# A two-layer attention kernel on eight cores: loads counted by consumer, square roots on ScalarE, weight groups and row biases on GpSimd

## The chip, the cores and the metric

The kernel runs on the eight cores of one Trainium2 chip. Each core has a TensorE (PE, with its weight loads as PEld), a VectorE (DVE), a ScalarE (ACT), a GpSimd (POOL) and a SyncE (SP), each with its own instruction stream; semaphores order them. Every core computes its own 256 of the 2048 rows of x. The metric is the device time in microseconds of the slowest core.

## The reference

x has 2048 rows of 256 features; `ctx` has as many. There are two layers, each an attention and a feed-forward, each added to x, with the attention and the first feed-forward behind a layer norm.

```
x += attention0(layernorm(x), ctx)     # 16 heads of 16; q, k, v rounded to int8 steps; every row
                                       # looks at all 2048 keys; probabilities rounded to 255 steps
x += ffn0(layernorm(x))                # xq = round(rmsnorm(x, g) * 127/max|.|); ternary w1, w2, w3
                                       # h = silu(xq1 @ w1) * (xq2 @ w2); out = round(rmsnorm(h, g3)..) @ w3
x += attention1(layernorm(x), ctx)     # latent attention: kv_c = ctx @ W_kvc (64 wide), q_c = x @ W_dq
                                       # (96 wide), rope part, 16 heads of 128, a mask from the token index
x += ffn1(layernorm(x))                # per group of 64 weights: scale = mean|w|,
                                       # w_hat = clip(round(w / scale), -1, 1) * scale in bf16
                                       # h = silu(gate) * up; out = rms_norm(h) @ w_proj
```

A rounding to int8 needs the row's largest magnitude, a step (at least a floor), and the row divided by the step. Dividing by the root of a mean square before such a rounding changes only the step's floor and the level that is multiplied back.

## The kernel before

Every core holds its 256 rows as NT = 2 tiles of 128 rows. The program has four stages, each with one hand-ordered instruction list per engine, and a barrier between stages.

`l0_keys_values` makes the norm, queries, keys and values (until 74.9 us of the profiled span). `l0_attention` (74.9 to 188.7) runs N0 = 32 steps, one for each head and tile: TensorE makes 2048 scores (`score`), VectorE scales them in two halves from PSUM to SBUF and keeps each half's least value (`scale`, L992), VectorE joins the two into the exponential's bias (`row_bias`, L997), ScalarE takes the exponential into 8 bits (L1021), TensorE turns pairs of bytes (`turn`, L948), VectorE or ScalarE moves them (L912, L914), GpSimd spreads them to bf16 (L1060) and TensorE weighs the values (`weigh`, L962). Beside that, GpSimd casts the ternary weights of the first feed-forward (at steps 8, 12 and 16), adds a bias to x (step 4) and makes the second attention's mask (step 20). The class `L1Prepare` loads what the second attention's keys need; TensorE's `compress` (L782) stands in step 3.

`l0_project_ffn` (188.7 to 253.5) projects the attended rows, folds weight pairs of the second attention (`move_folded` on ScalarE), and runs the first feed-forward: VectorE takes mean and mean square, the reciprocal root by a bit trick and three Newton rounds (`rsqrt`, L110 to L115, pairs of 128x1 instructions), and the rounding to int8; ScalarE does Silu (L1157) and the sum of squares of h; VectorE takes the largest |h| (L1237), the root of the mean square by the same Newton rounds, and the steps; then h is rounded (L1178, L1247), turned and projected.

`l1_attention_ffn` (253.5 to 310.7) is the second attention and feed-forward. Its six weight groups of 128 x 1024 go through GpSimd: quotient (L646), cast to int8 (L647), then ScalarE's sign (L653), then GpSimd's scale (L661), minus w (L662), plus w (L663); TensorE turns a made group (`turn_groups`) and ScalarE moves it (`move_groups`). EARLY_GROUPS = 4 are made in the stage before. In this stage VectorE and GpSimd share the softmax's subtraction (L1521, L1620) and division (L1532, L1627); `gate_up` (L1691) and `turn_h` (L1701) are TensorE's products of the feed-forward.

All eight loads of `L1Prepare.load` raise one semaphore, and its three readers wait for all:

```
get(k.w_dq[:], k.ins["L1_xattn_W_dq"].rearrange("(b p) n -> p b n", p=P))
...
def compress(self, pe):
    pe.wait_ge(self.loaded, self.n_loads * DMA)
```

Of the kernel before, what the change touches and what calls it, by code (L numbers as in the profile page):

```python
# [24 lines left out]
P = 128  # L25
# [125 lines left out]
def layernorm_scale(k, vec, norm, shift=True):  # L151
# [7 lines left out]
    if norm["rms_eps"] is None:  # L159
        link(vec.tensor_scalar(var[:, cols], mv[:, cols, 1], 1e-5, None, ALU.add))  # L160
    else:
        link(vec.tensor_scalar(var[:, cols], mv[:, cols, 1], 1e-5, norm["rms_eps"], ALU.add, ALU.mult))
        link(vec.tensor_tensor(var[:, cols], var[:, cols], mv[:, cols, 1], ALU.add))
    rsqrt(vec, link, k.rstd[:, cols], var[:, cols], norm["tmp"][:, cols])
    if shift:
        vec.scalar_tensor_tensor(k.shift[:, cols], mv[:, cols, 0], -1.0, k.rstd[:, cols], ALU.mult, ALU.mult).then_inc(norm["ready"], 1)


def start(k):
# [8 lines left out]
    k.unused = k.sb("unused", [P, 1])  # L178
    k.wp = k.sb("wp", [P, KB, D])
# [31 lines left out]
NW = 3  # L211


def l0_keys_values(k):
# [77 lines left out]
    with nc.Block() as block:  # L292
# [394 lines left out]
def l1_begin(k):  # L687
# [4 lines left out]
    k.g_q8 = k.sb_later("g_q8", [P, 2, NGR, GROUP], I8)  # L692
    k.g_hat = k.sb_later("g_hat", [P, 2, NGR, GROUP], BF16)
# [1150 lines left out]
```

## Time and profile before

| | us |
| --- | --- |
| median of three runs | 308.02 |
| the runs | 305.74, 308.67, 308.02 |
| profiled execution, span of the slowest core (core 3) | 310.7 |
| spans of the other cores | 297.3 to 305.4 |
| busy on core 3: PE, DVE, ACT, POOL | 216.6, 248.0, 168.6, 162.3 |

The profile is one execution. Its span is that of core 3, whose instructions the timelines below show unless another core is named; the stages meet at barriers, so the windows by stage cut it cleanly. Its own time is 310.7, against the runs' 308.02.

### The profile page before, as it was taken

How to read it: one execution, taken by the hardware profiler on the slowest of the kernel's cores; microseconds unless marked ns; L12 is line 12 of the kernel's file. 1: busy time of each engine (PE TensorE's matmuls, PEld its weight loads, DVE VectorE, ACT ScalarE, POOL GpSimd, SP SyncE). 2: the span in 40 equal slices, each digit the busy share in tenths (PEclk: the TensorE clock that was granted, in tenths of full speed). 3: DMA queues.
4: the chain of work that ended last, by engine and by line, in shares of the span. 5: the costliest groups of instructions: out<-in, count | busy, mean ns of one | idle time of the engine just before them, and what ended most of it. 6: DMA issues, size and time to landing. Idle time of an engine off the chain costs nothing. (4 is left out here: it accounts for less than half of the span.)

```text
span 310.7 us, 4939 instructions; the slowest of 8 cores (297.3 to 310.7 us)
## 1 busy us (share of the span) xinstructions
PE 216.6 (70%) x1903; PEld 146.0 (47%) x1903; DVE 248.0 (80%) x465; ACT 168.6 (54%) x196; POOL 162.3 (52%) x105
## 2 busy tenths in 40 slices
PE   0675989857507878787877698921710889979996
PEld 0552665554104554444544465700200668957565
DVE  0469989996903999999999968899799885693785
ACT  1106729777722999999999953401730334355510
POOL 6004845532121678688897666995097039475000
PEclk9999988876655677868888855885765799999999
DMA  5999300001999600000000003000000000000001
GB/s 108 116 284 319 70 1 0 2 0 10 156 239 265 217 17 2 2 0 2 2 0 2 3 1 103 0 0 0 0 0 0 3 0 2 2 2 0 0 2 35
DMA packets 9975, 15.29 MB, mean 49 GB/s; under 512 B 1472, under 2 KB 7424, under 8 KB 9728
## 3 DMA queue, kind: packets, MB, share of 16 engines
q1 hardware_dynamic: 7616, 13.41, 17.0%
q0 software_dynamic: 2336, 1.57, 3.8%
q8 instruction: 15, 0.25, 0.3%
q14 instruction: 8, 0.07, 0.1%
HBM read 16.29 MB, written 0.26 MB: 53 GB/s over the span
## 5 line engine op out<-in xcount | busy, mean ns | idle before, releaser
L992 DVE TENSOR_SCALAR_CACHE_REDUCE neg_scores<-ps_s,neg_q_step 128x1024 f32<-128x1024 f32 x64 | 80.3, 1278 | 15.9 <-PE ps_s L938 15.4
L1060 POOL TENSOR_SCALAR probsT<-words 128x2048 bf16<-128x2048 uint8 x31 | 58.7, 1897 | 36.0 <-ACT words L914 24.7
L1021 ACT ACTIVATE probs<-neg_scores,exp_bias 128x2048 uint8<-128x2048 f32 x32 | 63.8, 1996 | 3.2 <-DVE exp_bias L997 3.2
L938 PE MATMUL ps_s<-kT,qT 128*128 128x512 bf16 x128 | 47.9, 469 | 3.1 <-DVE neg_scores L992 2.0
L948 PE MATMUL ps_w<-ident,probs 128*128 128x128 bf16 x244 | 23.7, 255 | 16.7 <-DVE words L912 12.5
L948 PEld LDWEIGHTS ps_w<-ident,probs 128*128 128x128 bf16 x244 | 19.3, 115 | 31.3 <-issue 28.6
L914 ACT ACTIVATE words<-ps_w 128x1024 uint16<-128x1024 uint16 x20 | 20.4, 1018 | 16.6 <-PE ps_w L948 16.6
L327 PE MATMUL ps_k<-w_qkv,condT 128*128 128x256 f32 x64 | 17.0, 426 | 12.1 <-DMA condT<-in_condT 9.6
L495 POOL TENSOR_TENSOR rest<-kf,parts 128x1024 f32<-128x1024 f32 x4 | 8.5, 2128 | 29.0 <-ACT parts L421 29.0
L962 PEld LDWEIGHTS ps_o<-v_int,probsT 128*128 128x128 bf16 x512 | 18.2, 100 | 11.5 <-issue 8.0
L646 POOL TENSOR_TENSOR g_hat<-g_w,g_inv 128x1024 bf16<-128x1024 bf16 x6 | 11.4, 1901 | 19.0 <-POOLq L1136 14.2
L327 PEld LDWEIGHTS ps_k<-w_qkv,condT 128*128 128x128 f32 x64 | 13.4, 216 | 15.3 <-issue 11.9
L962 PE MATMUL ps_o<-v_int,probsT 128*128 128x16 bf16 x512 | 18.1, 171 | 1.8 <-POOL probsT L1060 1.1
L354 PE MATMUL ps_v<-condT,w_qkv 128*128 128x512 f32 x32 | 16.6, 669 | 2.5 <-DVE q L517 1.8
L661 POOL TENSOR_TENSOR g_hat<-g_hat,g_scale 128x1024 bf16<-128x1024 bf16 x6 | 11.4, 1900 | 12.1 <-ACT g_hat L653 12.0
L662 POOL TENSOR_TENSOR g_hat<-g_hat,g_w 128x1024 bf16<-128x1024 bf16 x6 | 13.9, 2319 | 0.5
L938 PEld LDWEIGHTS ps_s<-kT,qT 128*128 128x128 bf16 x128 | 10.4, 108 | 7.2 <-DVE neg_scores L992 4.3
L374 PE MATMUL ps_t<-ident,parts 128*128 128x128 bf16 x128 | 10.0, 247 | 5.3 <-DVE kT L553 2.6
L663 POOL TENSOR_TENSOR g_w<-g_w,g_hat 128x1024 bf16<-128x1024 bf16 x6 | 13.0, 2175 | 0.5
L497 POOL TENSOR_TENSOR parts<-rest,parts 128x1024 bf16<-128x1024 f32 x4 | 9.7, 2424 | 5.8 <-ACT parts L425 5.8
L374 PEld LDWEIGHTS ps_t<-ident,parts 128*128 128x128 bf16 x128 | 9.1, 112 | 6.9 <-issue 4.9
L140 DVE BATCH_NORM_STATS2 stats_ln<-x 128x6 f32<-128x256 f32 x8 | 3.3, 425 | 10.6 <-DMA x<-in_x 10.4
(274 smaller groups left out, 517.3 us busy)
## 6 DMA issues: line engine op xcount, KB each, us to landing
condT<-in_condT SPq DMA_DIRECT2D x4, 512.0 KB, 10.4
w_o<-in_W_oH SPq DMA_DIRECT2D x1, 2048.0 KB, 23.2
w<-in_L_ffn_w1T SPq DMA_DIRECT2D x1, 1024.0 KB, 11.1
w<-in_L_ffn_w2T SPq DMA_DIRECT2D x1, 1024.0 KB, 13.0
w<-in_L_ffn_w3T SPq DMA_DIRECT2D x1, 1024.0 KB, 17.4
g_w<-in_L_ffn_w_gate_up POOLq DMA_DIRECT2D x1, 1024.0 KB, 22.3
uqT<-in_W_uqT SPq DMA_DIRECT2D x1, 768.0 KB, 11.1
wqr<-in_W_qr_twice SPq DMA_DIRECT2D x1, 768.0 KB, 19.9
```

The source lines that it names most:

```text
L327: last = pe.matmul(ps_k[:, i, :], condT[:, b, tok], w[:, b, D:2 * D], start=(b == 0), stop=(b == KB - 1))
L354: last = pe.matmul(ps_v[n % 2][:], w[:, b, 2 * D + c * P:2 * D + (c + 1) * P], condT[:, b, j * 512:(j + 1) * 512], start=(b == 0), stop=(b ...
L374: last = pe.transpose(ps_t[i % TURNED][:, a, :], rows[:, a, :], k.ident16[:])
L662: link(pool.tensor_tensor(hat, hat, w, ALU.subtract))
L663: pool.tensor_tensor(w, w, hat, ALU.add).then_inc(k.g_made, 1)
L914: eng.activation(to, source, ACT.Copy).then_inc(words_by_act, 1)
L938: last = pe.matmul(ps_s[m % SLOTS][:, j * 512:(j + 1) * 512], k.qT[:, t, h % 2, h // 2, :], k.kT[:, h // 2, cols], start=True, stop=True)
L948: last = pe.transpose(to, rows[:, b * P:(b + 1) * P], k.ident16[:])
L962: last = pe.matmul(k.ps_o[:, n * HD0:(n + 1) * HD0], probsT[:, n % BUFS, b, r, :], k.v_int[:, b, r, h * HD0:(h + 1) * HD0], start=(b + r = ...
L992: vec.tensor_scalar(neg[:, n % NEGS, c * HALF:(c + 1) * HALF], ps_s[m % SLOTS][:], k.neg_q_step[:, t, h:h + 1], None, ALU.mult, ALU.min, a ...
L1021: act.activation(probs[:, n % BUFS, :], neg[:, n % NEGS, :], ACT.Exp, bias=bias[:, n % BUFS:n % BUFS + 1], scale=-1.0, accum_out=k.expsum[ ...
L1060: pool.tensor_scalar(probsT[:, n % BUFS], flat(words[:, n % WORD_BUFS]).bitcast(U8).rearrange("p (b n r) -> p b r n", r=2, n=P), 1.0, 0.0, ...
```

## The change

Five things change. The loads get four semaphores, by who reads them, and a new order. The row bias moves from VectorE to GpSimd, three rows ahead of the cast that GpSimd does. In the first feed-forward, the reciprocal roots become ScalarE's Sqrt, which yields the floor of a row's step; each tile is measured and stepped by itself, and ScalarE rounds x by adding and later subtracting a large constant (ROUNDER), so that the turns of x are in f32. The weight groups lose ScalarE's sign: GpSimd clips, casts to int8 and casts back, and EARLY_GROUPS is 2; groups 0, 1 and 2 are made in the third stage (group 1 behind the levels, group 2 behind the rounded h), groups 3 to 5 in the last. The remaining Newton rounds work on single columns with TENSOR_SCALAR.

```
@@ rsqrt @@
-    link(vec.tensor_scalar(v, v, -0.5, None, ALU.mult))
+    link(*[vec.tensor_scalar(v[:, c], v[:, c], -0.5, None, ALU.mult) for c in cols])
...
-        link(*[vec.scalar_tensor_tensor(tmp[:, c], y[:, c], v[:, c], y[:, c], ALU.mult, ALU.mult) for c in cols])
+        link(*[vec.tensor_scalar(tmp[:, c], y[:, c], y[:, c], v[:, c], ALU.mult, ALU.mult) for c in cols])
@@ groups @@
+def round_groups(k, pool, n):
+    link(pool.tensor_tensor(hat, w, k.g_inv[:, n].unsqueeze(2).to_broadcast([P, NGR, GROUP]), ALU.mult))
+    link(pool.tensor_scalar(q8, hat, 1.0, -1.0, ALU.min, ALU.max))
+    link(pool.tensor_scalar(hat, q8, 1.0, 0.0, ALU.mult, ALU.add))
+    link(pool.tensor_tensor(hat, hat, k.g_scale[:, n].unsqueeze(2).to_broadcast([P, NGR, GROUP]), ALU.mult))
-def signs(k, act, n):
-    act.activation(k.g_hat[:, n % 2], k.g_q8[:, n % 2], ACT.Sign).then_inc(k.g_signed, 1)
+def make_groups(k, pool, n):
+    round_groups(k, pool, n)
+    detour(k, pool, n)
@@ L1Prepare @@
+        get(self.w_kvc[:], k.ins["W_kvc_twice"].rearrange("(b p) n -> p b n", p=P), self.latent_loaded)
+        get(self.cond[:], k.ins["condT"].rearrange("(b p) n -> p b n", p=P)[:, :, 0:OWN], self.latent_loaded)
+        get(self.key[:], k.ins["key_index"].partition_broadcast(P), self.mask_loaded)
...
+        get(k.w_dq[:], k.ins["L1_xattn_W_dq"].rearrange("(b p) n -> p b n", p=P), k.query_loaded)
     def compress(self, pe):
-        pe.wait_ge(self.loaded, self.n_loads * DMA)
+        pe.wait_ge(self.latent_loaded, 2 * DMA)
@@ l0_attention, GpSimd @@
+            def row_bias(n):
+                pool.wait_ge(scaled, 2 * n + 2)
+                need(pool, exp_done, n - BUFS + 1)
...
+            AHEAD = 3
+            for n in range(AHEAD):
+                row_bias(n)
             for n in range(N0 - 1):
+                if n + AHEAD < N0:
+                    row_bias(n + AHEAD)
-EARLY_GROUPS = 4
+EARLY_GROUPS = 2
@@ l0_project_ffn, ScalarE @@
+            def root(t):
+                act.wait_ge(var_ready, t + 1)
+                act.activation(floor[:, t:t + 1], norm["var"][:, t:t + 1], ACT.Sqrt, scale=FLOOR * FLOOR).then_inc(floor_ready, 1)
+            def round_rows(t):
+                for j in range(2):
+                    act.activation(rounded[:, t, j], xg[:, t, j], ACT.Identity, bias=k.consts[:, 0:1], scale=inv[:, t, j:j + 1]).then_inc(rounded_ready, 1)
...
+            root(0)
+            for a in range(EARLY_FOLDS):
+                move_folded(k, act, a, ps_vo[a % 2])
+            round_rows(0)
+            root(1)
             move_rows(0)
...
+                act.activation(hfloor[:, t:t + 1], squares[:, t:t + 1], ACT.Sqrt, bias=k.consts[:, 2:3], scale=FLOOR * FLOOR / FF).then_inc(hfloor_ready, 1)
@@ l0_project_ffn, VectorE @@
-            rsqrt(vec, link, rms[:], ms[:], tmp[:])
...
+            vec.wait_ge(hfloor_ready, NT)
+            link(*[vec.tensor_scalar(hstep[:, c], hmax[:, c], 1 / 127.0, hfloor[:, c], ALU.mult, ALU.max) for c in cols])
+            for c in reversed(cols):
+                vec.reciprocal(hinv[:, c], hstep[:, c]).then_inc(hinv_ready, 1)
@@ l0_project_ffn, GpSimd @@
+            make_groups(k, pool, 0)
+            pool.wait_ge(level_ready, 2 * NT)
+            make_groups(k, pool, 1)
+            pool.wait_ge(h16_ready, NT)
+            make_groups(k, pool, 2)
@@ l1_attention_ffn, GpSimd, TensorE @@
+            make_groups(k, pool, 3)
+            round_groups(k, pool, 4)
...
+            detour(k, pool, 4)
+            make_groups(k, pool, 5)
...
             gate_up(0)
+            turn_groups(k, pe, 5, ps_g4[3])
             gate_up(1, of=range(2))
```

GpSimd at the beginning of the first attention, before: a level, two clearings, then the casts of the rows' bytes (`probsT`), with the sum of x at step 4.

```order
L1045 TENSOR_SCALAR level<-w_log_ratio 128x3
L766 MEMSET kv 128x512
L767 MEMSET kvT 128x512
L1060 TENSOR_SCALAR probsT<-words 128x2048 x4
L1055 TENSOR_TENSOR x<-x,bias_p 128x512
```

The same place after, where `exp_bias` is the row bias.

```order
L771 MEMSET kvT 128x512
L1050 TENSOR_SCALAR exp_bias<-least 128x1 x4
L1071 TENSOR_SCALAR probsT<-words 128x2048
L1050 TENSOR_SCALAR exp_bias<-least 128x1
...
L1050 TENSOR_SCALAR exp_bias<-least 128x1
L1066 TENSOR_TENSOR x<-x,bias_p 128x512
L1071 TENSOR_SCALAR probsT<-words 128x2048
```

Each cast now has one row bias ahead of it, and four stand ahead of the first.

VectorE in the first feed-forward from the means of x to the Newton rounds, before (`f_xg` is x centred and multiplied by the gains, `rstd` and `tmp_ln` are the Newton rounds' tiles).

```order
L148 BN_AGGR mv_ln<-stats_ln 128x2 x2
L1209 SCALAR_TENSOR_TENSOR f_xg<-x,mv_ln,gains 128x512
L1213 TENSOR_REDUCE f_amax<-f_xg 128x2
L162 TENSOR_SCALAR var_ln<-mv_ln 128x2
L163 TENSOR_TENSOR var_ln<-var_ln,mv_ln 128x2
L110 TENSOR_SCALAR rstd<-var_ln 128x2
L111 TENSOR_SCALAR var_ln<-var_ln 128x2
L114 SCALAR_TENSOR_TENSOR tmp_ln<-rstd,var_ln 128x1 x2
L115 SCALAR_TENSOR_TENSOR rstd<-tmp_ln,rstd 128x1 x2
```

The same place after, for the first tile and the beginning of the second.

```order
L1231 BN_AGGR mv_ln<-stats_ln 128x2
L1232 TENSOR_SCALAR var_ln<-mv_ln 128x1
L1233 TENSOR_SCALAR var_ln<-var_ln,mv_ln 128x1
L1237 SCALAR_TENSOR_TENSOR f_xg<-x,mv_ln,gains 128x512
L1239 TENSOR_REDUCE f_amax<-f_xg 128x2
L1244 TENSOR_SCALAR f_step<-f_amax,f_floor 128x1 x2
L1246 RECIPROCAL f_inv<-f_step 128x1 x2
L1247 RECIPROCAL f_over<-f_floor 128x1
L1249 TENSOR_SCALAR f_level<-f_step,f_over,level_floor 128x1 x2
L1229 TENSOR_TENSOR x<-ps_fh,x 128x256
```

The Newton rounds are gone, the steps (`f_step`), their reciprocals and the levels stand in their place, and the second tile's sum (L1229) has moved behind them.

GpSimd in the last stage, before, from group 5's cast to int8 (L647) to the end; `a_sm` is the softmax's subtraction, `a_probs` its division.

```order
L647 TENSOR_SCALAR g_q<-g_hat 128x1024
L661 TENSOR_TENSOR g_hat<-g_hat,g_scale 128x1024
L662 TENSOR_TENSOR g_hat<-g_hat,g_w 128x1024
L663 TENSOR_TENSOR g_w<-g_w,g_hat 128x1024
L1620 TENSOR_TENSOR a_sm<-a_sm,a_top 128x512
L1627 TENSOR_TENSOR a_probs<-a_ex,a_total 128x512
...
L661 TENSOR_TENSOR g_hat<-g_hat,g_scale 128x1024
L662 TENSOR_TENSOR g_hat<-g_hat,g_w 128x1024
L663 TENSOR_TENSOR g_w<-g_w,g_hat 128x1024
```

The same place after, from group 4's last rounding steps.

```order
L654 TENSOR_TENSOR g_hat<-g_hat,g_scale 128x1024
L1651 TENSOR_TENSOR a_sm<-a_sm,a_top 128x512
L1658 TENSOR_TENSOR a_probs<-a_ex,a_total 128x512
...
L661 TENSOR_TENSOR g_hat<-g_hat,g_w 128x1024
L662 TENSOR_TENSOR g_w<-g_w,g_hat 128x1024
L651 TENSOR_TENSOR g_hat<-g_w,g_inv 128x1024
L652 TENSOR_SCALAR g_q<-g_hat 128x1024
L653 TENSOR_SCALAR g_hat<-g_q 128x1024
L654 TENSOR_TENSOR g_hat<-g_hat,g_scale 128x1024
L661 TENSOR_TENSOR g_hat<-g_hat,g_w 128x1024
L662 TENSOR_TENSOR g_w<-g_w,g_hat 128x1024
```

Behind the last probabilities there stood three steps of group 5; now there stand two of group 4 and all six of group 5.

## Rows read from the trace of the kernel before

**Rows 1.** Windows of two stages: length, busy (instructions) PE to POOL, clock, DMA.

```profile
74.90:188.70 113.80, 80.82 (x925) 49.25 (x926) 94.47 (x179) 88.82 (x92) 72.35 (x45) 0.70 0.28 63
188.70:253.50 64.80, 32.06 (x200) 21.00 (x200) 58.85 (x108) 21.21 (x30) 37.46 (x20) 0.70 0.05 13
```

**Rows 2.** Timeline and DMA view (us to landing): loads, `compress`; last row core 1.

```profile
75.31 0.46 SPq L750 DMA_DIRECT2D w_kvc<-in_W_kvc_twice  x1
w_kvc<-in_W_kvc_twice SPq DMA_DIRECT2D x1, 128.0 KB, 5.2
95.25 0.80 PE L782 MATMUL ps_o<-cond_own,w_kvc 128*128 128x256 f32 x1 [11.69 <-DMA w_dq<-in_L_xattn_W_dq]
86.92 0.29 PEld L782 LDWEIGHTS ps_o<-cond_own,w_kvc 128*128 128x128 f32 x1 [7.44 <-DMA w_dq<-in_L_xattn_W_dq]
```

**Rows 3.** First attention: exponentials by source line, then timeline (VectorE, mask).

```profile
L1021 ACT ACTIVATE probs<-neg_scores,exp_bias x32: 1988/1996/2003, 79.5 to 179.7; 128x2048 uint8<-128x2048 f32 x32
154.53 0.61 POOL L774 TENSOR_TENSOR mask<-key_index,segf 128x256 f32<-128x256 f32 x1
155.82 1.27 DVE L992 TENSOR_SCALAR_CACHE_REDUCE neg_scores<-ps_s,neg_q_step 128x1024 f32<-128x1024 f32 x1
157.02 0.20 DVE L997 TENSOR_SCALAR exp_bias<-least 128x1 f32<-128x1 f32 x1
157.57 0.73 POOL L777 TENSOR_TENSOR mask<-mask,g_q 128x256 f32<-128x256 f32 x1
```

**Rows 4.** GpSimd instructions by groups (mean ns), and timeline about 108.

```profile
L1060 POOL TENSOR_SCALAR probsT<-words 128x2048 bf16<-128x2048 uint8 x31 | 58.7, 1897 | 36.0 <-ACT words L914 24.7
L1045 POOL TENSOR_SCALAR level<-w_log_ratio 128x3 f32<-128x3 f32 x1 | 0.3, 276 | 0.0
108.38 1.27 POOL L1055 TENSOR_TENSOR x<-x,bias_p 128x512 f32<-128x512 f32 x1
108.75 0.21 DVE L997 TENSOR_SCALAR exp_bias<-least 128x1 f32<-128x1 f32 x1
```

**Rows 5.** Timeline of the first feed-forward: start, length, idle before.

```profile
206.45 2.11 POOL L662 TENSOR_TENSOR g_hat<-g_hat,g_w 128x1024 bf16<-128x1024 bf16 x1
206.49 2.22 DVE L114 SCALAR_TENSOR_TENSOR tmp_ln<-rstd,var_ln 128x1 f32<-128x1 f32 x2
216.55 0.60 ACT L1151 ACTIVATE f_qT<-ps_ft 128x512 bf16<-128x512 bf16 x1 [13.82 <-PE ps_ft L1314]
217.17 1.28 ACT L1165 ACT_TABLE_LOAD   x1
219.19 0.69 ACT L1157 ACTIVATE f_sil<-ps_fh,f_level 128x512 f32<-128x512 f32 x1 [0.52 <-PE ps_fh L1327]
230.10 0.72 DVE L1239 TENSOR_SCALAR f_ms<-f_squares 128x2 f32<-128x2 f32 x1
241.21 1.15 ACT L1178 ACTIVATE f_h<-f_hg,f_hinv 128x1024 int8<-128x1024 f32 x1 [12.27 <-DVE f_hinv L1244]
```

**Rows 6.** Groups on GpSimd: the three kinds of step of a weight group.

```profile
L646 POOL TENSOR_TENSOR g_hat<-g_w,g_inv 128x1024 bf16<-128x1024 bf16 x6 | 11.4, 1901 | 19.0 <-POOLq L1136 14.2
L647 POOL TENSOR_SCALAR g_q<-g_hat 128x1024 int8<-128x1024 bf16 x6 | 6.3, 1049 | 0.5
L662 POOL TENSOR_TENSOR g_hat<-g_hat,g_w 128x1024 bf16<-128x1024 bf16 x6 | 13.9, 2319 | 0.5
```

**Rows 7.** Timeline of the last stage, attention and the feed-forward's first products.

```profile
268.17 0.69 DVE L1521 TENSOR_TENSOR a_sm<-a_sm,a_top 128x512 f32<-128x512 f32 x1
276.03 1.04 POOL L1627 TENSOR_TENSOR a_probs<-a_ex,a_total 128x512 f32<-128x512 f32 x1 [1.62 <-DVE a_total L1527]
288.39 2.97 PE L1691 MATMUL ps_aq<-wguT,h_parts 128*128 128x512 bf16 x13
293.79 0.60 PE L1701 MATMUL ps_ap<-ident,h_h 128*128 128x128 f32 x4
294.00 0.42 ACT L1484 ACTIVATE h_parts<-h_rest 128x256 bf16<-128x256 f32 x1 [0.49 <-DVE h_rest L1546]
```

More of the change, by code:

```diff
@@ L1083, in l0_project_ffn @@
     cols = k.sb("attn_cols", [P, NT, KB, P])
-    xg = k.sb("f_xg", [P, NT, 2, D])
+    xg = k.sb("f_xg", [P, NT, 2, KB, P])
     amax = k.sb("f_amax", [P, NT, 2])
+    floor = k.sb("f_floor", [P, NT])
+    over = k.sb("f_over", [P, NT])
+    step = k.sb("f_step", [P, NT, 2])
     inv = k.sb("f_inv", [P, NT, 2])
     level = k.sb("f_level", [P, NT, 2])
-    q8 = k.sb("f_q8", [P, NT, 2, D], I8)
-    q16 = k.sb("f_q16", [P, NT, 2, KB, P], BF16)
+    rounded = k.sb("f_rounded", [P, NT, 2, KB, P])
     qT = k.sb("f_qT", [P, NT, 2, KB, P], BF16)
@@ L1229, in _, with largest @@
-            vec.wait_ge(level_ready, NT)
+                link(vec.bn_stats(norm["stats"][:, t, :], k.x[:, t, :]))
+                link(vec.bn_aggr(norm["mv"][:, t, :], norm["stats"][:, t, :]))
+                link(vec.tensor_scalar(norm["var"][:, cols[t]], norm["mv"][:, t, 1:2], 1e-5, norm["rms_eps"], ALU.add, ALU.mult))
+                vec.tensor_scalar(norm["var"][:, cols[t]], norm["var"][:, cols[t]], norm["mv"][:, t, 1:2], None, ALU.add).then_inc(var_ready, 1)
+            def largest(t):
+                link(vec.scalar_tensor_tensor(xg[:, t].rearrange("p j b n -> p j (b n)"), k.x[:, t, :].unsqueeze(1).to_broadcast(shape),
+                                              norm["mv"][:, t, 0:1], gains[:], ALU.subtract, ALU.mult))
+                link(vec.tensor_reduce(amax[:, t], xg[:, t].rearrange("p j b n -> p j (b n)"), AX.X, ALU.max, apply_absolute_value=True))
@@ new lines, in steps @@
+            def steps(t):
+                vec.wait_ge(floor_ready, t + 1)
+                one = floor[:, cols[t]]
+                link(*[vec.tensor_scalar(step[:, t, j:j + 1], amax[:, t, j:j + 1], 1 / 127.0, one, ALU.mult, ALU.max) for j in range(2)])
+                for j in range(2):
+                    vec.reciprocal(inv[:, t, j:j + 1], step[:, t, j:j + 1]).then_inc(inv_ready, 1)
+                link(vec.reciprocal(over[:, cols[t]], one))
+                for j in range(2):
+                    vec.tensor_scalar(level[:, t, j:j + 1], step[:, t, j:j + 1], over[:, cols[t]], k.level_floor[:, j:j + 1], ALU.mult, ALU.mult).then_inc(level_ready, 1)
@@ L1230, in _ @@
+            vec.wait_ge(k.biased, 1)
+            vec.wait_ge(gains_loaded, 3 * DMA)
+            attended(0)
+            largest(0)
+            steps(0)
+            attended(1)
+            largest(1)
+            steps(1)
+            vec.wait_ge(level_ready, 2 * NT)
             for t in range(NT):
@@ L1498, in _ @@
             cut(1)
-            for n in range(1, 2 * NT):
+            move_groups(k, act, 5, ps_g4[3])
+            silu(1)
+            for n in range(2, 2 * NT):
                 silu(n)
@@ L1632, in _ @@
             for g in range(G):
+                if g == 1:
+                    turn_groups(k, pe, 2, ps_g4[0])
                 for m in range(2):
```

226 lines of the change are left out of this document (94 added, 132 removed).

## The prediction

> **What bounds the kernel now.** I read the busy times by stage first, then each stage's chain. No engine bounds the whole. In the first attention VectorE leads with 94.47 of 113.80 us, in the stage of the first feed-forward with 58.85 of 64.80 us, where TensorE is half idle [rows 1]. So the question for each part is which wait ends last at its place.
>
> The first attention has a hole. TensorE asks for the small latent product `compress` at 95.25 − 11.69 = 83.56 us and gets it at 95.25, released by the eighth load of one shared counter, `w_dq`, which the product doesn't read; what it reads, `w_kvc`, was issued at 75.31 and lands in 5.2 us [rows 2]. Outside that hole 31 steps of ScalarE's exponential take (179.7 − 79.5 − 11.7) / 31 = 2.86 us each [rows 3]. VectorE's two scalings at 1.20 (155.82 to 157.02), a bias and every third of the word copies fill nearly all of that; ScalarE's exponential is 1.99 and GpSimd's cast 1.90 [rows 3, 4].
>
> In the first feed-forward two chains of tiny VectorE instructions hold everything. ScalarE sits idle for 13.82 us, from 202.73 until 216.55, and again until 241.21 behind a second chain that begins at 230.10 [rows 5]. Many members of the first take 1 us apiece rather than 0.15, as the pair at 206.49 (2.22 for two 128x1 instructions) beside GpSimd's product at 206.45 [rows 5].
>
> **The change, part by part**, against the profiled 310.7 us.
>
> *Loads: −11.7.* `compress` now waits for `w_kvc` and `cond_own`, which are issued first. With `w_kvc` landing at about 75.31 + 5.2 = 80.5, some 3 us ahead of 83.56, the wait goes whole on this core [rows 2]. On core 1 the same wait is 7.44 [rows 2], so the ends are −7.4 and −11.7. What is late next: the key product needs `w_kr` and the table only behind the last row, the mask its two loads at row 20, and the query weights are asked for in the next stage; all are long landed.
>
> *Row bias to GpSimd: −2.3.* VectorE loses 32 instructions of 0.20; the one at 157.02 starts 0.07 before the end of the scaling ahead of it (155.82 + 1.27), so 0.13 each: 31 × 0.13 = 4.0 at best [rows 3]. GpSimd gains 32. The trace has no 128x1 there; a 128x3 took 0.28 [rows 4], so a row costs it 1.90 + 0.28 = 2.18 of 2.8 us, with room. Queued behind each bias on GpSimd is the cast of a row three older; ahead of it stand, at four rows, the x sum (1.27), and at row 20 the mask, from before 154.53 to 158.30 [rows 3, 4]. The biases run three rows ahead, which covers the weight casts (1.9 each) but not all of the mask: I take off 1.3 there, and 0.4 for scores that TensorE then delivers too late. The ends are −4.0 and, if releases across engines eat the three rows' lead, +4.
>
> *First feed-forward, first chain: −12.0.* The mean square's root becomes one ScalarE instruction per tile, and seven small VectorE instructions make the steps and levels of a tile. VectorE is then done before ScalarE's last early fold, which ends at 202.73 [rows 5]; group 0 on GpSimd, at 188.7 + 10.4, is over by then as well. Behind 202.73 come two roundings (0.5 each, by the 0.60 of a 128x512 move), f32 turns (0.7), the move (0.7), and what today lies between the end of the move, 217.15, and the first Silu at 219.19 (2.04: a table load of 1.28 beside TensorE's product) [rows 5]: 202.73 + 1.0 + 0.7 + 0.7 + 2.04 = 207.2 against 219.19.
>
> *From the first Silu to the largest |h|: +1.2.* Today 230.10 − 219.19 = 10.9. GpSimd's group 1 now begins just there, and both 128x1024 multiplications (two inputs in memory) fall beside it; the second tile's two roundings come between Silus. I take the two roundings, 1.1, as the size.
>
> *Second chain: −10.2.* Today 241.21 − 230.10 = 11.1 [rows 5]. Now ScalarE takes the roots from the squares while VectorE is still reducing: after the last `h`, a square (1.15 by the row of the same width), a table load (1.28) and two roots (0.2 each) make 2.8 us, about what multiplying and reducing take VectorE, so both meet. Left are two steps and two reciprocals, 0.85. If the roots come 1.4 late, it is −8.8.
>
> Of that table load: it took 1.28 with ScalarE idle ahead of it [rows 5]. The Trainium skill, page "ScalarE: Activation LUTs", section "Rules for kernel authors", tells authors to do all of one table set before switching, and its section "What ACT_TABLE_LOAD costs" gives some 2.66 us with a drain. This speaks against two more loads; by it the floor of h would be 1.4 later and the sum 1.4 higher. The row shows no drain, yet none stands right behind a wide instruction.
>
> *Rest of that stage: +1.4.* GpSimd makes group 2 (10.4 us, below) behind `h16`, and VectorE's centring of x and the scales of group 4 meet it; columns taken one at a time in the last norm add some 0.2 here, and as much in the first stage (+0.2 there).
>
> *Second attention: +5.3.* A group on GpSimd now costs 2 × 1.90 + 1.05 + 0.95 (casting back, by half of the 1.90 of a 2048-wide cast) + 2 × 2.3 = 10.4 us [rows 4, 6], where ScalarE's sign did one step. Three groups are made here, where it was two. Turning group 2 among the queries adds 0.4. GpSimd makes group 3 and rounds 4 until some 16.5 us into the stage (10.4 + 5.8 and gaps); VectorE's two-input subtraction, today at 268.17, 14.7 in and then 15.1, waits for that [rows 7]: +1.4; another 0.4 at the last probabilities. Then GpSimd's last probabilities, today ended at 277.07, end at 279.3, and 2.3 × 2 + 10.4 later, at 294.3 on today's scale, group 5 is made [rows 6, 7]. TensorE turns it right behind `gate_up(0)`, which ended at about 291.1 [rows 7]: everything behind starts 0.5 + 294.3 − 291.1 = 3.7 later, so the second cut, ended today at 294.42, ends at 298.1, the group's move (1.0) at 299.1, and `turn_h(0)`, today 293.79 and now 296.0 by the delays named, starts at 299.1: +3.1. Bounds: 0 if GpSimd's steps hide, 8 if the moves of 3 and 4 wait too.
>
> Sum: 0.2 − 11.7 − 2.3 − 12.0 + 1.2 − 10.2 + 1.4 + 5.3 = −28.1, so 282.6 for the profiled execution. The runs' median, 308.02, is 2.7 below 310.7; by difference that is 279.9, by ratio 280.1: **280.0**.
>
> **The rivals.**
> (1) The wait on loads stays, since landing is set by all transfers together: for it, `w_dq` landed only 16 us after its issue; against it, `w_kvc` took 5.2 on the same queue [rows 2]. 280 + 11.7 = 291.7.
> (2) GpSimd paces the first attention: a bias that costs 1.15 with its releases gives rows of 3.05 where I have 2.78, so 31 × 0.27 = 8.4: 288.4. For: the same engine casts every row, and its own small rows are few. Against: 0.28 in the one nearest row [rows 4].
> (3) More collisions: GpSimd's groups now run through the stages where VectorE has pairwise inputs. The row at 206.49 shows 1 us where 0.15 would do [rows 5]; six or so such hits are 6 us: 286. Against: a 128x1 bias took 0.21 inside GpSimd's sum at 108.38 to 109.65 [rows 4], and one-column instructions with scalars are what the change writes. The Trainium skill, page "SBUF — State Buffer", section "Who interferes with whom", says that VectorE with two inputs in memory contends with a GpSimd instruction that reads there, the later one blocking wholly. By that rule (3) is what remains for multiplications, centring and shifts; both rows agree with it.
> (4) Better: bias gain whole (1.7 more), no collision before the largest |h| and behind it (2.6), half of the last stage's 5.3: 273.
> (5) Slower than before: GpSimd's bias on the critical ring. If one costs 1.8 us or more, rows take 1.90 + 1.8 = 3.7, which is 0.85 over 2.86, 31 times 26 us, as much as the other parts give together (28.1 − 2.3 = 25.8); from there on the kernel is slower, 308 and above. Nothing in the trace is near that: 0.28 [rows 4].
>
> **How the numbers follow.** Forecast 0.62, (1) 0.05, (2) 0.12, (3) 0.13, (4) 0.05, (5) 0.03. Its own range is 274 to 286: down by 1.7 of the bias, some 4 of the last stage; up by the loads' 4.3 on another core, 1.4 of the roots. The range takes in (2), (3) and (4), with a little round their ends: 272 to 289. Outside are (1), (5) and the tails of the others, some 0.2 in all. A change within 1% (3 us) can't be told from none here. Faster 0.95, same 0.02, slower 0.03.
>
> **What the profile after would show.** `compress` without a wait on a load, at about 83.6; 32 biases on GpSimd of 0.2 to 0.3 each and exponentials 2.78 apart, with one longer step near row 20; the first Silu some 18.5 us after the stage's start (30.5 today); the rounding of h within 2 us of the largest |h|; a wait of TensorE for the sixth group ahead of the last layer's second product. Wrong would be: exponentials that wait on the bias row after row, roots that end well after the largest |h|, or 128x1 instructions of VectorE that take 1 us.

## The result, and the profile after

The changed kernel took 284.21 us in the median of four runs (281.62 to 285.34), the kernel before 306.88 beside it: a ratio of 0.926, with a 95% interval of 0.918 to 0.935. The forecast was 280.0, in a range of 272 to 289. The profiled execution has a span of 281.9, again on core 3, 28.8 less than the profiled execution before; the sum of the terms was −28.1. The medians differ by 22.7 only. In some executions one die is slowed as a whole: the ratios leave such runs out, the medians don't, and where the table of the experiments has a blank or fewer cores, the profiled execution was one of these.

By stage on core 3, with the columns of [rows 1] (first attention, first feed-forward, last stage):

```profile
70.80:172.70 101.90, 72.58 (x925) 43.47 (x925) 90.46 (x147) 88.52 (x92) 81.90 (x77) 0.89 0.31 70
172.70:220.60 47.90, 35.20 (x184) 21.26 (x184) 37.22 (x88) 22.03 (x36) 31.58 (x18) 0.73 0.05 17
220.60:281.90 61.30, 53.69 (x492) 40.02 (x492) 42.35 (x97) 20.62 (x33) 36.17 (x23) 1.00 0.02 5
```

The first attention went from 113.8 to 101.9, the stage of the first feed-forward from 64.8 to 47.9, the last from 57.2 to 61.3. The first stage went from 74.9 to 70.8, with the same work but for a few single columns: before, core 3 had the longest first stage of the eight (their mean was 71.6, and is 71.0 after), so most of these 4 us are this core's in that execution and not the change's. The mean over the eight cores is the better measure of each part, and the table below gives it.

Where `compress` waited [rows 2], there is no wait:

```profile
70.92 0.37 SPq L754 DMA_DIRECT2D w_kvc<-in_W_kvc_twice  x1
w_kvc<-in_W_kvc_twice SPq DMA_DIRECT2D x1, 128.0 KB, 2.8
78.40 1.03 PE L786 MATMUL ps_o<-cond_own,w_kvc 128*128 128x256 f32 x4
```

`w_kvc` is issued first, lands 2.8 us later, and TensorE runs `compress` (L786) at 78.40 in its order, with nothing idle ahead of it.

The exponentials and GpSimd's mask, which answer to [rows 3, 4]:

```profile
L1021 ACT ACTIVATE probs<-neg_scores,exp_bias x32: 1987/1993/2002, 75.4 to 164.0; 128x2048 uint8<-128x2048 f32 x32
138.57 0.61 POOL L778 TENSOR_TENSOR mask<-key_index,segf 128x256 f32<-128x256 f32 x1
139.10 1.99 ACT L1021 ACTIVATE probs<-neg_scores,exp_bias 128x2048 uint8<-128x2048 f32 x1
141.63 0.72 POOL L781 TENSOR_TENSOR mask<-mask,g_q 128x256 f32<-128x256 f32 x1
142.45 1.90 POOL L1071 TENSOR_SCALAR probsT<-words 128x2048 bf16<-128x2048 uint8 x1
144.44 0.31 POOL L1050 TENSOR_SCALAR exp_bias<-least 128x1 f32<-128x1 f32 x1
144.78 2.00 ACT L1021 ACTIVATE probs<-neg_scores,exp_bias 128x2048 uint8<-128x2048 f32 x1 [2.68 <-POOL exp_bias L1050]
```

31 steps in 164.0 − 75.4 us are 2.86 each, the 2.86 of before outside the hole. The reader is to see the mask: its instructions run from 138.3 to 142.35, the cast of row 20 follows, and only then GpSimd comes to the next row's bias, at 144.44. ScalarE's exponentials, elsewhere 2 to 4 us apart, stand 5.68 apart here (139.10 to 144.78), and the bracket names the bias.

The first feed-forward, which answers to [rows 5]:

```profile
187.00 0.60 ACT L854 ACTIVATE wvo<-ps_fh 128x512 f32<-128x512 f32 x1 [0.31 <-PE ps_fh L848]
187.49 1.08 ACT L1166 ACTIVATE f_rounded<-f_xg,consts,f_inv 128x256 f32<-128x256 f32 x2
189.38 0.69 ACT L1170 ACTIVATE f_qT<-ps_ft,consts 128x512 bf16<-128x512 f32 x1 [0.72 <-PE ps_ft L1343]
190.09 1.28 ACT L1189 ACT_TABLE_LOAD   x1
191.49 0.67 ACT L1176 ACTIVATE f_sil<-ps_fh,f_level 128x512 f32<-128x512 f32 x1
194.53 2.92 DVE L1266 TENSOR_TENSOR f_hg<-f_h,gain 128x1024 f32<-128x1024 f32 x1
196.45 2.98 POOL L661 TENSOR_TENSOR g_hat<-g_hat,g_w 128x1024 bf16<-128x1024 bf16 x1
201.15 0.19 ACT L1180 ACTIVATION_READ_ACCUMULATOR f_junk<-f_h 128x1 f32 x1
201.36 1.28 ACT L1200 ACT_TABLE_LOAD   x1
202.65 0.48 ACT L1200 ACTIVATE f_hfloor<-f_squares,consts 128x1 f32<-128x1 f32 x2
202.75 1.22 DVE L1268 TENSOR_REDUCE f_hmax<-f_hg 128x1 f32<-128x1024 f32 x1
204.69 1.15 ACT L1205 ACTIVATE f_h<-f_hg,f_hinv 128x1024 int8<-128x1024 f32 x1 [1.08 <-DVE f_hinv L1272]
```

The last early fold ends at 187.60, the two roundings, the turn and the move follow at once, and the first Silu stands 18.8 us behind the stage's start, where it was 30.5. Over the eight cores it stands 15.0 to 18.8 behind, 16.3 in the mean, where it was 30.3; core 3 is the last of them. From there to the largest |h| (203.97) it takes 12.5, with the multiplication at 194.53 stretched from 1.23 to 2.92 beside GpSimd's group 1. The second chain is the 0.7 us between 203.97 and 204.69, where it was 11.1. The table load at 201.36 starts within 0.02 us of the end of the square's read-out and takes 1.28, and the root follows it at once.

Behind it VectorE's centring meets GpSimd's group 2:

```profile
212.58 2.75 DVE L1293 TENSOR_SCALAR f_xc<-x,mv_ln 128x256 f32<-128x256 f32 x2
213.07 2.11 POOL L661 TENSOR_TENSOR g_hat<-g_hat,g_w 128x1024 bf16<-128x1024 bf16 x1
```

The pair takes 2.75 us, where the same pair took 0.62 before, with GpSimd idle.

The last stage, which answers to [rows 7]:

```profile
235.43 0.69 DVE L1553 TENSOR_TENSOR a_sm<-a_sm,a_top 128x512 f32<-128x512 f32 x1
235.63 2.25 POOL L654 TENSOR_TENSOR g_hat<-g_hat,g_scale 128x1024 bf16<-128x1024 bf16 x1
256.26 1.71 DVE L1582 TENSOR_TENSOR h_parts<-h_rest,h_parts 128x256 bf16<-128x256 f32 x1 [0.48 <-ACT h_parts L1513]
257.77 2.18 POOL L662 TENSOR_TENSOR g_w<-g_w,g_hat 128x1024 bf16<-128x1024 bf16 x1
260.00 0.62 PE L677 MATMUL ps_ap<-ident,g_w 128*128 128x128 bf16 x8 [0.94 <-POOL g_w L662]
264.89 0.66 PE L1737 MATMUL ps_ap<-ident,h_h 128*128 128x128 f32 x4 [1.43 <-ACT wpT L688]
```

Group 5 ends at 259.95, TensorE waits 0.94 for it and turns it, and `turn_h(0)` (L1737) waits 1.43 for ScalarE's move: 44.3 us into the stage, where it was 40.3. VectorE's subtraction at 235.43 wasn't held (0.69); GpSimd's own product was, by a little (2.25). The product at 256.26 was held: 1.71, where it took 0.42.

### The profile page after: what moved, and what is told of

Read it like the earlier page. It is cut to its first block and busy times, and to the rows that moved or that the text cites. A ratio compares the mean times of both kernels' runs of the same rounds, so it can differ in the third digit from the quotient of the medians.

```text
span 281.9 us, 4977 instructions; the slowest of 8 cores (274.6 to 281.9 us)
## 1 busy us (share of the span) xinstructions
PE 210.5 (75%) x1903; PEld 139.2 (49%) x1903; DVE 227.1 (81%) x417; ACT 169.1 (60%) x202; POOL 178.4 (63%) x146
## 5 line engine op out<-in xcount | busy, mean ns | idle before, releaser
L999 DVE TENSOR_SCALAR_CACHE_REDUCE neg_scores<-ps_s,neg_q_step 128x1024 f32<-128x1024 f32 x64 | 79.0, 1280 | 8.0 <-PE ps_s L944 7.7
L944 PE MATMUL ps_s<-kT,qT 128*128 128x512 bf16 x128 | 41.5, 412 | 3.8 <-DVE neg_scores L999 2.3
L954 PE MATMUL ps_w<-ident,probs 128*128 128x128 bf16 x244 | 20.8, 233 | 17.7 <-DVE words L918 8.0
L954 PEld LDWEIGHTS ps_w<-ident,probs 128*128 128x128 bf16 x244 | 16.2, 104 | 31.4 <-issue 25.9
L968 PEld LDWEIGHTS ps_o<-v_int,probsT 128*128 128x128 bf16 x512 | 17.1, 99 | 18.7 <-POOL probsT L1071 11.4
L332 PE MATMUL ps_k<-w_qkv,condT 128*128 128x256 f32 x64 | 16.1, 409 | 9.8 <-DMA condT<-in_condT 8.1
L332 PEld LDWEIGHTS ps_k<-w_qkv,condT 128*128 128x128 f32 x64 | 12.9, 207 | 12.6 <-issue 10.7
L359 PE MATMUL ps_v<-condT,w_qkv 128*128 128x512 f32 x32 | 17.2, 686 | 0.0
L1050 POOL TENSOR_SCALAR exp_bias<-least 128x1 f32<-128x1 f32 x32 | 9.2, 288 | 11.8 <-DVE neg_scores L999 9.2
L502 POOL TENSOR_TENSOR parts<-rest,parts 128x1024 bf16<-128x1024 f32 x4 | 10.4, 2593 | 8.7 <-ACT parts L430 8.7
L944 PEld LDWEIGHTS ps_s<-kT,qT 128*128 128x128 bf16 x128 | 9.4, 101 | 6.9 <-DVE neg_scores L999 4.6
L654 POOL TENSOR_TENSOR g_hat<-g_hat,g_scale 128x1024 bf16<-128x1024 bf16 x6 | 11.7, 1957 | 0.5
## 6 DMA issues: line engine op xcount, KB each, us to landing
condT<-in_condT SPq DMA_DIRECT2D x4, 512.0 KB, 12.2
w<-in_L_ffn_w2T SPq DMA_DIRECT2D x1, 1024.0 KB, 16.3
```

The lines of the kernel that those rows point to most:

```text
L332: last = pe.matmul(ps_k[:, i, :], condT[:, b, tok], w[:, b, D:2 * D], start=(b == 0), stop=(b == KB - 1))
L359: last = pe.matmul(ps_v[n % 2][:], w[:, b, 2 * D + c * P:2 * D + (c + 1) * P], condT[:, b, j * 512:(j + 1) * 512], start=(b == 0), stop=(b ...
L944: last = pe.matmul(ps_s[m % SLOTS][:, j * 512:(j + 1) * 512], k.qT[:, t, h % 2, h // 2, :], k.kT[:, h // 2, cols], start=True, stop=True)
L954: last = pe.transpose(to, rows[:, b * P:(b + 1) * P], k.ident16[:])
L968: last = pe.matmul(k.ps_o[:, n * HD0:(n + 1) * HD0], probsT[:, n % BUFS, b, r, :], k.v_int[:, b, r, h * HD0:(h + 1) * HD0], start=(b + r = ...
L999: vec.tensor_scalar(neg[:, n % NEGS, c * HALF:(c + 1) * HALF], ps_s[m % SLOTS][:], k.neg_q_step[:, t, h:h + 1], None, ALU.mult, ALU.min, a ...
```

## The experiments

The time is the median of all runs of a kernel. The ratio is to the kernel before as it ran beside each of them (its medians were 306.0 to 307.5). The stages are means over the eight cores of the time between the barriers, in us, each of one profiled execution:

| kernel | time, median | ratio to before | first attention | first ffn | last stage |
| --- | --- | --- | --- | --- | --- |
| before | 306.9 | 1 | 108.9 | 64.8 | 57.1 |
| changed | 284.2 | 0.926 (0.918 to 0.935) | 99.6 | 45.2 | 62.6 |
| changed, again (e5) | 284.4 | 0.926 (0.920 to 0.932) | 100.4 | 46.2 | 62.1 |
| e1, loads alone | 297.0 | 0.969 (0.965 to 0.973) | 98.7 | 65.6 | 57.4 |
| e2, bias on VectorE | 281.7 | 0.921 (0.916 to 0.927) | | | |
| e9, the same again | 281.8 | 0.921 (0.915 to 0.926) | 98.2 | 44.8 | 61.6 |
| e3, Newton on single columns | 300.2 | 0.977 (0.970 to 0.984) | | 59.7 (cores 4 to 7) | 57.8 |
| e4, roots on VectorE | 288.3 | 0.938 (0.934 to 0.943) | 99.9 | 50.5 | 61.2 |
| e6, mask spread | 282.3 | 0.920 (0.915 to 0.924) | 98.5 | 45.4 | 61.6 |
| e7, one group ahead | 285.8 | 0.932 (0.927 to 0.936) | 99.7 | 49.6 | 60.3 |
| e8, group 5 late | 282.3 | 0.922 (0.918 to 0.927) | 100.2 | 45.9 | 60.9 |
| e10, e2 and e8 | 280.3 | 0.915 (0.908 to 0.921) | 98.3 | 46.1 | 60.3 |

The first theory is the prediction's: each term at its place. The rival for each part is that its gain came from elsewhere.

**e1, the loads alone**, on the kernel before:

```
-        pe.wait_ge(self.loaded, self.n_loads * DMA)
+        pe.wait_ge(self.latent_loaded, 2 * DMA)
```

> The kernel before with the loads' new order and their four semaphores, nothing else. Theory (the wait for the last of eight loads goes whole): TensorE's compress starts when it is asked for, at about 78 to 84 us, without a wait on a DMA, and the first attention is shorter by what the eight cores waited, 7.4 to 12.6 us, about 9.5 in the mean: 297 us. Rival (the wait moves to another transfer or to the next engine): less than 4 us, 303 or more.

Measured: 297.0, the first attention 10.2 us shorter in the mean, the other stages within 0.8 of what they were. The wait goes whole and nothing takes its place. The exponentials are 2.79 us apart in the mean over the cores here, with the bias still on VectorE, where the prediction reckoned from 2.86, read on core 3.

**e2 and e9, the row bias back on VectorE**, on the changed kernel:

```
+                if 1 <= n <= N0:
+                    row_bias(n - 1)      # VectorE, between the two scalings
...
-                if n + AHEAD < N0:
-                    row_bias(n + AHEAD)  # GpSimd
```

> The changed kernel with the row bias back on VectorE. The prediction's term: 2.3 us slower than the changed kernel, 286.5. Theory after the trace: rows away from the mask are 2.73 us apart with the bias on GpSimd and 2.86 with it on VectorE, a gain of 4, but the mask's five instructions stand ahead of a bias and cost about 4 at one place, so the two cancel: 284 plus or minus 1.5, exponentials 2.86 apart, and no hole at the mask. Rival (GpSimd paces the attention): faster by 3 or more, 281.

> The changed kernel with the row bias back on VectorE once more, beside the others of this call: 281.7, a ratio of 0.921 to the kernel before.

Measured: 281.7 and 281.8, by the medians 2.5 us faster than the changed kernel. By the ratios (0.921 against 0.926) it is 1.6, the intervals overlap, and these two didn't run beside the changed kernel. The pair that settles the sign is e8 and e10 below, which ran beside each other and differ by this edit alone: 282.3 and 280.3, or 2.1 us by the ratios. The first attention agrees: 98.2 to 98.7 with the bias on VectorE (e1, e9, e10), 99.6 to 100.4 with it on GpSimd (changed, e5, e4, e7, e8), some 1.6 us in the mean. Neither the prediction's term nor the cancelling of 4 against 4 holds: the move of the bias was a loss, of about 2 us of time. The 2.86 that was expected with the bias on VectorE wasn't there either: e9 runs its exponentials 2.78 apart.

**e6, the mask's five instructions spread over five rows**, on the changed kernel:

```
-                if n == 20:
-                    prepare.mask(pool)
+                if n in (18, 20, 22, 24, 26):
+                    prepare.mask(pool, (n - 18) // 2)
```

> The changed kernel with the mask's five instructions on GpSimd one at a time, ahead of the casts of rows 18, 20, 22, 24 and 26, and not all ahead of row 20. Theory (the bias on GpSimd gains 4 over its 31 rows and loses 4 at the mask): the step of 5.7 us between two exponentials at the mask goes, the first attention takes 96.5 rather than 99.6 us, 281 in all. Rival (the bias on GpSimd costs on every row, through the releases from VectorE to GpSimd to ScalarE): 283.5 or more, and exponentials still 2.8 apart.

Measured: 282.3, 2.1 below the changed kernel that ran beside it (e5). The exponentials' mean distance falls from 2.84 to 2.75 over the eight cores, so the mask was the hole, but the stage is no shorter than with the bias on VectorE, 98.5 against 98.2, though that runs its exponentials 2.78 apart. The theory's 96.5 and 281 weren't reached, and the rival's 283.5 and 2.8 weren't met. Exponentials and GpSimd's last casts on core 0:

```profile
L1027 ACT ACTIVATE probs<-neg_scores,exp_bias x32: 1988/1993/2003, 76.6 to 162.2; 128x2048 uint8<-128x2048 f32 x32
162.23 5.62 POOL L1077 TENSOR_SCALAR probsT<-words 128x2048 bf16<-128x2048 uint8 x3
```

The last exponential starts at 162.2, and at 162.23 GpSimd still has three casts to do, 5.62 us, one behind another: the casts, not the biases, are what is late at the end. In the mean over the cores the last cast ends 5.7 us behind the start of the last exponential here, 4.3 in e9, and the stage ends 8.7 behind it here, 7.25 in e9. What the rows gained is given back at the end.

The same 28 rows on core 0, here and with the bias on VectorE (e9): length, busy (instructions) from PE to POOL, clock, DMA. GpSimd is the last of the five engines.

```profile
91.84:167.85 76.01, 53.89 (x757) 32.62 (x769) 71.68 (x114) 70.17 (x72) 71.11 (x63) 0.96 0.18 51
91.16:169.12 77.96, 53.91 (x793) 35.26 (x807) 76.18 (x145) 73.50 (x75) 65.02 (x38) 0.96 0.22 61
```

In e6 GpSimd hasn't one gap above 0.14 us between its 63 instructions: 28 casts (53.1), 26 biases (7.5), the mask, the casts of weights and the sum of x (10.7), and 4.9 in the steps from one instruction to the next. That is 76.0 / 28 = 2.71 us a row, where the exponentials come every 2.75: GpSimd itself sets the pace, and has next to no room. In the changed kernel too it has no gap above 0.14 on core 3 from 101.64 to 151.49. In e9 its casts wait more than 20 us of the stretch for words that VectorE and ScalarE move.

**e3, Newton on single columns alone**, on the kernel before:

```
-    link(vec.tensor_scalar(v, v, -0.5, None, ALU.mult))
+    link(*[vec.tensor_scalar(v[:, c], v[:, c], -0.5, None, ALU.mult) for c in cols])
...
-        link(*[vec.scalar_tensor_tensor(tmp[:, c], y[:, c], v[:, c], y[:, c], ALU.mult, ALU.mult) for c in cols])
+        link(*[vec.tensor_scalar(tmp[:, c], y[:, c], y[:, c], v[:, c], ALU.mult, ALU.mult) for c in cols])
```

> The kernel before with the Newton rounds and the norm's small steps on single columns, all still on VectorE; the chain for the mean square of h keeps two two-column instructions. Theory (much of the two chains was collisions of two-input and two-column instructions with GpSimd, not the number of instructions): the small instructions take 0.15 to 0.3 us each, and the two chains lose about 5 us each: 297. Rival (the gain of the first feed-forward comes from ScalarE's roots): 1 us or less, 306.

Measured: 300.2, with the first feed-forward 59.7 against 64.8. This lies between the theory's 297 and the rival's 306. Rows of VectorE, and one of GpSimd, on core 5 of that execution:

```profile
190.59 2.35 DVE L1227 TENSOR_TENSOR f_q<-f_xg,f_inv 128x512 int8<-128x512 f32 x1
195.12 2.07 DVE L1229 TENSOR_TENSOR f_level<-f_amax,level 128x2 f32<-128x2 f32 x1
211.18 0.46 DVE L114 TENSOR_SCALAR f_tmp<-f_rms,f_ms 128x1 f32<-128x1 f32 x2
217.06 2.44 POOL L663 TENSOR_TENSOR g_hat<-g_hat,g_w 128x1024 bf16<-128x1024 bf16 x1
217.57 2.49 DVE L1249 TENSOR_SCALAR f_h<-f_hg 128x1024 bf16<-128x1024 f32 x1
```

And a pair of the old form in the kernel before, with GpSimd idle:

```profile
249.93 0.35 DVE L114 SCALAR_TENSOR_TENSOR tmp_ln<-rstd,var_ln 128x1 f32<-128x1 f32 x2
```

The pairs of single columns take 0.46 now [rows 5], while two-column and 512-wide products with GpSimd at work beside them still take 2 us. What is dear is the old form beside a busy GpSimd (2.22 [rows 5]): with GpSimd idle the same pair takes 0.35, and the single columns, at 0.46, are slower.

On cores 4 to 7 the first chain (the stage's start to the first Silu) goes from 30.3 to 23.9 us and the second from 11.5 to 4.9. That is 13 us in the chains, of which 5 arrive in the stage: the way from the first Silu to the largest |h| is 1.3 longer, and what lies behind the rounding of h 6.5 longer, 18.8 where it was 12.3. The weight groups, which used to run beside the slow second chain, now run beside VectorE's rounding of h, as at 217.06 above: its three wide rows take 2.33, 2.49 and 2.60, where they took 0.75, 0.69 and 0.69. The last stage is 0.6 longer on single columns. These 5 us can be had with the roots left where they are.

**e4, the roots back on VectorE**, on the changed kernel (Newton on single columns, a tile at a time, and neither Sqrt nor its table loads):

```
-                act.activation(floor[:, t:t + 1], norm["var"][:, t:t + 1], ACT.Sqrt, scale=FLOOR * FLOOR).then_inc(floor_ready, 1)
+                rsqrt(vec, link, root_y[:, cols[t]], v[:, cols[t]], root_tmp[:, cols[t]])
+                link(vec.tensor_scalar(to[:, cols[t]], v[:, cols[t]], root_y[:, cols[t]], -2.0 * FLOOR, ALU.mult, ALU.mult))
```

> The changed kernel with the roots back on VectorE as Newton rounds on single columns, per tile, without ScalarE's two extra table loads. Theory (the columns and the order by tile did it, the engine little): the first Silu moves by less than 1 us, since the early folds on ScalarE end last anyway; the second chain grows from 0.7 to about 4 us: 3 to 4 us slower, 287.5. Rival (ScalarE's roots are the gain): 15 us or more slower, 300.

Measured: 288.3, the first feed-forward 50.5 rather than 45.2 to 46.2. VectorE's second chain on core 3:

```profile
196.80 0.21 DVE L1269 TENSOR_SCALAR f_ms<-f_squares 128x1 f32<-128x1 f32 x2
197.55 0.46 DVE L114 TENSOR_SCALAR f_root_tmp<-f_root_y,f_ms 128x1 f32<-128x1 f32 x2
201.19 1.15 ACT L1199 ACTIVATE f_h<-f_hg,f_hinv 128x1024 int8<-128x1024 f32 x1 [5.27 <-DVE f_hinv L1274]
```

It begins at 196.80 and ends with the rounding of h at 201.19, 4.4 us where the changed kernel has 0.7. ScalarE's Sqrt is worth some 4 us of time. Taken in this order, of the 19.6 us that this stage lost in the mean, 5.1 are the single columns by themselves (e3), 4 to 5 the Sqrt (50.5 against 46.2 and 45.2), and the other 9 or 10 what lies between e3 and e4: a tile at a time, the rounding on ScalarE, and the groups' new places, which keep them off the rounding of h. These three were not taken apart.

**e5, the changed kernel again**, for runs beside e6 and e7.

> The changed kernel itself once more, for runs beside those of the next three: 284 plus or minus 1.5, a ratio of 0.926 to the kernel before.

Measured: 284.4, a ratio of 0.926.

**e7, GpSimd one group ahead**, on the changed kernel:

```
             make_groups(k, pool, 0)
-            pool.wait_ge(level_ready, 2 * NT)
             make_groups(k, pool, 1)
+            pool.wait_ge(level_ready, 2 * NT)
+            make_groups(k, pool, 2)
             pool.wait_ge(h16_ready, NT)
-            make_groups(k, pool, 2)
+            make_groups(k, pool, 3)
```

> The changed kernel with GpSimd one group ahead: group 1 right behind group 0, group 2 behind the levels, group 3 behind the rounded h, and in the last stage group 4 whole, 5 rounded ahead of the softmax and finished behind it. Theory (the last stage's loss is the wait for group 5 ahead of turn_h): TensorE's wait at the sixth group goes and the last stage takes 58.5 rather than 61.2 us at full clock; group 1 now lies beside the second tile's centring and costs up to 1: 281.5. Rival (collisions in the first feed-forward take it back): 284.

Measured: 285.8; the last stage gains 1.3 on cores at full clock (61.2 to 59.9), and the first feed-forward loses about 4 (49.6 against 45.2 and 46.2). The rival holds. VectorE's rounding of h (L1276) and its cast (L1278) beside GpSimd's group 2, on core 7:

```profile
202.22 2.44 POOL L661 TENSOR_TENSOR g_hat<-g_hat,g_w 128x1024 bf16<-128x1024 bf16 x1
202.72 2.49 DVE L1276 TENSOR_SCALAR f_h<-f_hg 128x1024 bf16<-128x1024 f32 x1
204.74 2.45 POOL L662 TENSOR_TENSOR g_w<-g_w,g_hat 128x1024 bf16<-128x1024 bf16 x1
205.14 2.60 DVE L1278 CAST f_h<-f_h 128x1024 bf16<-128x1024 int8 x1
```

Each VectorE row here ends 0.55 us behind the GpSimd row ahead of it (204.66 and 205.21; 207.19 and 207.74), as if it had waited for that to end: the two that took 0.69 in the changed kernel take 2.49 and 2.60. The wait on the levels, which looks like lost time on GpSimd, is what keeps group 2 off them. It is the collision of e3 once more.

**e8, group 5 turned late**, on the changed kernel:

```
             gate_up(0)
-            turn_groups(k, pe, 5, ps_g4[3])
...
                 gate_up(n)
+                if n == 2:
+                    pe.wait_ge(hT_ready, 1)
+                    turn_groups(k, pe, 5, ps_g4[3])
```

> The changed kernel with TensorE's turn of group 5 moved from behind gate_up(0) to behind gate_up(2), and ScalarE's move of it behind the third Silu; GpSimd's order stays. Theory (what the last stage lost is this wait and its turn and move ahead of turn_h(0), about 3 of 5): the last stage takes 58 to 58.5 rather than 61.2 us at full clock, 281.5 in all. Rival (the rest of the stage is paced by the softmax's delays and TensorE waits elsewhere): 60.5 and 283.5.

Measured: 282.3, the last stage 60.0 rather than 61.2 at full clock. TensorE on core 3:

```profile
257.07 3.08 PE L1727 MATMUL ps_aq<-wguT,h_parts 128*128 128x512 bf16 x13
263.03 0.44 PE L1716 MATMUL ps_ax<-ident,h_xn 128*128 128x128 f32 x2 [1.37 <-ACT h_xn L1507]
264.17 0.60 PE L1738 MATMUL ps_ap<-ident,h_h 128*128 128x128 f32 x4
```

No wait for a group is left, but 1.37 for `h_xn`, the second tile's norm: behind VectorE's product that GpSimd's group 5 stretches (1.70 here, as at 256.26 above). Of the last stage's 4 us at full clock the late turn gives back 1.2. The other 2.8 on core 3, against the kernel before: `gate_up(0)` starts 0.6 later (35.5 us into the stage, where it was 34.9), the turn of the second tile's norm is another 1.6 late behind `h_xn`, the turn of group 5 among the last products takes some 0.45, and 0.1 or 0.2 lies behind it. Single columns alone made this stage 0.6 longer (e3).

**e10, both edits.**

> Both edits: the row bias on VectorE and group 5 turned late. If the two are independent, their gains add: 2.5 and 3 from 284.3, 279. Rival (the wait for group 5 only moves to the later turn, or clocks eat it): 281.5.

Measured: 280.3, a ratio of 0.915 (0.908 to 0.921), the best here. The two gains, 2.5 and 2.0 from 284.3, would make 279.8; most of that is there.

## Why the prediction was right, and where not

*Loads, −11.7:* the mechanism is shown by e1; the size was that of the slowest core, and the mean over the cores is −10.2. The term was mis-sized, by 1.5, by taking it from core 3, whose wait was the longest of the eight.

*Row bias, −2.3:* this step failed, in its sign. It priced the bias well (0.28, measured 0.29), and then found room for it: 2.18 of 2.8 us a row. Measured: GpSimd had none. The weight casts, the mask and the sum of x also stand in its order, 10.7 us in 28 rows, and each instruction starts a little behind the last one, so a row costs it 2.71 of the 2.75 us between exponentials (e6). Nor were the 4.0 us there to win: the exponentials are 2.79 apart with the bias on VectorE (e1) and 2.75 with it on GpSimd and no hole at the mask (e6), 1.2 us over 31 steps. And the mask was to cost 1.3 of them: it holds a bias and through it the exponentials, and the three steps from 139.10 to 151.22 take 12.1 us, where three of 2.75 would be 8.2, so 3.9 are lost. In all the move costs 1.6 us of the stage and about 2 of time (e2, e9, e8 with e10), where 2.3 were to be won. The rival that GpSimd paces the attention was nearer, in that GpSimd's order sets the pace, but not by its condition: it wanted a bias of 1.15 on every row and 8.4 us for it.

*First chain, −12.0:* 30.5 to 18.8 on core 3, −11.7, with the steps in the predicted order behind the early folds. *To the largest |h|, +1.2:* 10.9 to 12.5, +1.6. *Second chain, −10.2:* 11.1 to 0.7, −10.4; roots and largest |h| meet at 203.1 and 203.97. *Rest, +1.4:* 12.2 (241.2 to 253.4) to 15.9, +3.7 on core 3, of which the centring is 2.1: this term was mis-sized. In the mean over the cores the stage lost 19.6, and these four terms add up to −19.6, but that is in part luck. Core 3 lost 16.9; in the mean over the cores the first chain gave −14.0, the way to the largest |h| +0.4, the second chain −10.5 and the rest +4.5, so the first is 2.0 better and the last 3.1 worse than forecast, and the execution of e5 lost 18.6. That ScalarE's roots are only 4 to 5 of these, and that as much comes from the form of VectorE's small instructions, the prediction didn't separate; e3 and e4 do.

*Table loads:* the prediction weighed 1.28 against the 2.66 that the Trainium skill gives for a switch of table sets with its drain (page "ScalarE: Activation LUTs", section "What ACT_TABLE_LOAD costs"). In the trace the load stands right behind a 128x1024 square and takes 1.28 with 0.02 ahead of it; the floor of h came at 203.1, ahead of the largest |h|. The measurement decides: the lower figure.

*Second attention, +5.3:* +5.5 in the mean, +4.1 on core 3. That the mean meets the term is in part luck: on the cores at full clock it is +4.0, and the rest of the mean is four cores whose clock fell. The composition was half wrong. Ahead of `gate_up(0)` 2.2 were forecast and 0.6 measured, since the subtraction that was to be held wasn't. Behind it group 5 delayed `turn_h(0)` as reckoned, but that wait alone is worth 1.2 (e8): with it gone, TensorE waits for `h_xn` behind VectorE's held product (1.71, where it took 0.42), which wasn't in the sum.

*The rule on pairwise inputs* (the Trainium skill, page "SBUF — State Buffer", section "Who interferes with whom", by which VectorE with two inputs in memory contends with a GpSimd instruction that reads there): the trace agrees for the multiplications (2.92) and for the 128x1 bias and steps, which no GpSimd row stretches. The prediction put the centring under that rule too, but the centring is a TENSOR_SCALAR with one wide input, and so is the rounding of h: 0.62 us became 2.75 at the centring, 0.69 became 2.49 in e7. For these the same section names two-port modes, which a TENSOR_SCALAR can enter and in which it contends with GpSimd; which mode these rows ran in, no run here shows.

*From the sum to the time:* the sum met the profiled spans, −28.1 for −28.8, by luck: 4.0 of these are the first stage of one core in one execution, which the sum didn't have. Against the medians, −22.7, the forecast is 4.2 us too low, and the bias (about 4, from −2.3 to some +2) and the loads (1.5) are more than that.

## What to carry to other kernels

Before a small step is moved to an engine with room, add up all that stands in that engine's order, the steps from one instruction to the next with it, and find the longest block there; the price of the step alone doesn't tell. Here the step cost 0.29 us, the order 2.71 of 2.75 us a row, and the block was 4 us of mask. A chain of tiny instructions that each take 1 us is first a question of their form beside a busy neighbour: single columns with scalars took 13 us off two chains before any engine was changed. But 8 of the 13 were lost again, as the neighbour's work then fell on wide instructions behind the chains, so where the neighbour's work lands is part of the same step. And a gain that is read off the slowest core should be read off the other cores too.

## What the runs showed of the hardware

The granted clock differs between cores at the same place, and a stage's length with it. The first 10.3 us of the first feed-forward's stage in the changed kernel, on core 3 and on core 2 (granted clock is the column behind the five engines):

```profile
172.70:183.00 10.30, 9.25 (x39) 6.54 (x40) 7.39 (x14) 2.52 (x5) 9.78 (x6) 0.56 0.23 76
```

```profile
168.80:179.10 10.30, 9.26 (x74) 7.05 (x74) 8.83 (x19) 4.79 (x9) 9.79 (x6) 1.00 0.23 76
```

At 0.56 of full speed, mostly the lower of the two levels (1.2 and 2.4 GHz), core 3 does 39 of TensorE's instructions in it, at 1.00 core 2 does 74, and that stage takes 47.9 us on the one and 43.1 on the other. The last stage takes 61.2 to 61.6 us on four cores and 63.1 to 64.6 on the four whose granted clock in its first 12 us is 0.71 to 0.84 (1.00 on the others). Before, all eight cores took 64.6 to 65.9 and 57.0 to 57.3 in these stages, though the granted clock in the same 10.3 us of the first was 0.60 to 1.00 there too: in that stage the chains on VectorE were what everything waited for [rows 5]. What decides which core gets which was not tried.
